# A transformer layer with delta-rule attention and sixteen experts: convolution weights folded on VectorE, a token-major experts' sum, table loads ahead, and a new order

**Trace summary.** How to read it: one execution, slowest core, us unless ns; L and a number is a source line. 1 busy time by engine, 2 the same in 40 slices (tenths; PEclk the granted TensorE clock), 3 DMA queues, 4 the chain that set the end, 5 groups by cost and what they waited for, 6 DMA issues and landing times.

```text
span 478.9 us, 15017 instructions
## 1 busy us (share of the span) xinstructions
PE 387.8 (81%) x6702; PEld 235.9 (49%) x6702; DVE 293.7 (61%) x923; ACT 162.0 (34%) x314; POOL 6.9 (1%) x13
## 2 busy tenths in 40 slices
PE   0897878978945699997997999989869999334992
PEld 0346864565934445644763455557445444023330
DVE  5673785136498914746888724678888432874543
ACT  2250103304621543065233432743331229233211
POOL 1000000000010000000010000000100000000000
PEclk9895898967886599898998999999997999755997
DMA  8870000600000033000000150000000000000000
GB/s 262 184 145 14 3 6 3 133 3 3 4 0 3 0 78 59 4 3 2 1 1 1 48 112 3 3 1 2 1 1 26 3 3 2 0 22 0 1 0 23
DMA packets 22104, 13.95 MB, mean 29 GB/s; under 512 B 7132, under 2 KB 20552, under 8 KB 21912
## 3 DMA queue, kind: packets, MB, share of 16 engines
q1 hardware_dynamic: 20968, 11.74, 10.9%
q10 hardware_dynamic: 1072, 1.25, 0.9%
HBM read 10.84 MB, written 2.15 MB: 27 GB/s over the span
## 4 chain that ended last, share of the span: by engine, by line
PE 62%; DVE 25%; ACT 7%; issue 4%; DMA 1%; ACTq 0%; DVEq 0%
PE PS L1350 47%; PE PS L1365 12%; PE PS L1371 3%; DVE SM L965 2%; DVE rs L770 2%; DVE rs L768 2%; DVE rs L769 2%; DVE x_all L797 1%; ACT x2n L451 1%; ACT L539 1%; DVE S L920 1%; ACT ysq L445 1%; DVE st L775 1%; DVE XV L906 1%; DMA x_all<-L_attn_hidden_states 1%
## 5 line engine op out<-in xcount | busy, mean ns | idle before, releaser
L1350 PE MATMUL PS<-x2T,w 128*128 128x512 f32 x128 | 70.5, 644 | 1.9 <-DVE ffn L1036 1.9
L1350 PE MATMUL PS<-xnT,wtap 128*128 128x512 f32 x96 | 49.7, 649 | 1.4 <-ACT xnT L427 1.4
L1365 PE MATMUL PS<-XV,sq 32*32 32x64 f32 (+1 forms) x2560 | 42.3, 221 | 10.5 <-DVE sq L909 8.9
L1365 PEld LDWEIGHTS PS<-XV,sq 32*32 32x32 f32 x2560 | 37.1, 115 | 21.7 <-DVE sq L909 12.4
L1350 PEld LDWEIGHTS PS<-toep,v 128*128 128x128 f32 (+1 forms) x288 | 38.7, 204 | 6.9 <-issue 4.8
L1350 PE MATMUL PS<-toep,v 128*128 128x128 f32 (+2 forms) x288 | 41.4, 293 | 0.0
L1350 PE MATMUL PS<-ffn,w 128*128 128x512 f32 x64 | 36.2, 665 | 6.3 <-DVE ffn L1050 6.3
L564 ACT ACTIVATE ffn<-PS 128x512 f32<-128x512 f32 x36 | 21.5, 597 | 44.5 <-PE PS L1350 41.6
L1050 DVE TENSOR_TENSOR ffn<-ffn,PS 128x512 f32<-128x512 f32 x36 | 24.6, 682 | 14.1 <-PE PS L1350 13.9
L500 ACT ACTIVATE u<-PS 128x64 f32<-128x64 f32 x32 | 7.2, 224 | 72.6 <-PE PS L1365 72.6
L920 DVE TENSOR_TENSOR S<-S,PS 128x64 f32<-128x64 f32 x32 | 6.9, 216 | 38.7 <-PE PS L1365 38.4
(11 more groups left out here) (184 smaller groups left out, 633.1 us busy)
## 6 DMA issues: line engine op xcount, KB each, us to landing
v<-v_phases SPq DMA_DIRECT2D x16, 288.0 KB, 4.8
x_all<-L_attn_hidden_states ACTq DMA_DIRECT2D x8, 128.0 KB, 5.6
toep<-fir_matrix SPq DMA_DIRECT2D x1, 1024.0 KB, 7.4
w<-L_ffn_W SPq DMA_DIRECT2D x4, 256.0 KB
v_phases<-vP SPq DMA_DIRECT2D x4, 256.0 KB, 2.7
out<-x_all SPq DMA_DIRECT2D x8, 128.0 KB, 2.0
toep<-fir_matrix SPq DMA_DIRECT2D x1, 512.0 KB, 7.4
w<-L_ffn_W SPq DMA_DIRECT2D x1, 512.0 KB
```

Source lines behind the costliest of these rows:

```text
L1350: return T.matmul(o, lhsT, rhs, start=start, stop=stop)
L1365: t = T.matmul(o[q, :], lhsT[q, :], rhs[q, :], start=start, stop=stop, tile_position=(32 * h, 32 * h))
```

**Starting point.**

| | before |
|---|---|
| time, median of 3 (lowest, highest) | 482.03 us (481.43, 482.74) |
| profiled execution, own time / span | 480.45 / 478.9 us |
| busy: TensorE, its weight loads, VectorE, ScalarE | 387.8, 235.9, 293.7, 162.0 us |
| chain that ended last: TensorE, VectorE, ScalarE | 62%, 25%, 7% |
| granted TensorE clock, mean | 0.877 |
| TensorE busy in 0 to 15 us / 400 to 450 us / 450 to 479 us | 4.20 / 27.28 / 20.41 us |

**Task.**

```python
# x: (2, 1024, 128); attention, then experts, each as x + layernorm(f(layernorm(x)))
q = silu(causal_dwconv(x @ w_q, conv_q_w))        # 4 taps, per channel; k and v alike
beta = sigmoid(x @ w_b)
...
A = einsum('bhnid,bhnjd->bhnij', kbc, kc)         # chunks of 32 tokens
sol = solve_triangular(eye + tril(A, -1), [vc, kbc])
...                                               # a scan over the chunks: 32 a sequence
u_adj = u_i - w_i @ S
out_i = q_i @ S + attn @ u_adj
S = S + k_i.T @ u_adj
...
streams = [fir1, fir3, fir7, fir15, fir31 of v, delta_out, v]
hmid = gelu([x, mean |streams|] @ gate_w1 + gate_b1)
wts = softplus(hmid @ gate_w2 + gate_b2) + 0.02   # normalised over the streams
o = rmsnorm(sum of the weighted streams) @ w_o
...
h = einsum('td,edh->teh', xf, W1)                 # 16 experts, top 2 by softmax
z = einsum('te,teh,ehd->td', cw, u * silu(g), W2)
ys = gated(xf @ Ws1) @ Ws2                        # the shared expert
out = z + ys
```

**Modification.** Weights: the taps come as rows broadcast to all partitions, and VectorE multiplies them with the untransposed weights; TensorE's turns, diagonals and products for this are gone, and only the router's matrix is still turned. The loads of these weights go out first. Norms: x's statistics of tiles 1 to 3 are taken in one pass. Experts: a unit's part of the sum is computed as four blocks of 128 tokens with the hidden layer as the stationary operand, token-major; the copy and the transposes behind it are gone. ScalarE: a one-column activation ahead of a function loads its table. The order of work on ScalarE, VectorE and TensorE is another one nearly everywhere.

```diff
-        diag = ffn[:, 0:3, :].rearrange("p i (t n) -> p i t n", t=4)
+        convrow = ffn[:, 0:3, :]
...
+        proj = [(convrow[:, i, :], w.rearrange("c k -> (c k)").partition_broadcast(128)) for i, w in ((2, conv_v), (1, conv_k), (0, conv_q))]
         early = [
-            (cst[:, :], consts[:, 0:C_HEAD]),
-            (convw[:, 0, :], conv_q), (convw[:, 1, :], conv_k), (convw[:, 2, :], conv_v),
             (wb_raw[:, :], w_b), (wg_raw[:, :], Wg),
...
         # SyncE's queue
+                for dst, src in proj:
+                    eng.dma_start(dst, src).then_inc(w_proj, 16)
+                eng.dma_start(cst[:, :], consts[:, 0:C_HEAD]).then_inc(w_cst, 16)
                 for dst, src in early:
...
         # ScalarE
+            def tables_of(function):
+
+                c = spare[0]
+                spare[0] += 1
+                eng.activation(aspare[:, c:c + 1], one[:, :], function)
...
-            def z_features(k):
-                eng.wait_ge(s["z_ps"], (PAIRS + 1) * (k + 1))
-                eng.activation(zT[:, :], bank(7), ACT.Copy).then_inc(s["zT_ready"], 1)
...
             gate_statistics(0)
+            tables_of(ACT.Gelu)
             gate(0, 0)
             gate(0, 1)
+            tables_of(ACT.Ln)
             softplus(0)
...
         # VectorE
-            for i in range(3):
-                for t in range(4):
-                    last = V.tensor_scalar(diag[:, i, t, :], ident, convw[:, i, t:t + 1], None, ALU.mult)
-            last.then_inc(wprep, 1)
-            eng.wait_ge(wprep_pe, 1)
-            V.tensor_copy(wrawT[:, :, :], bank(0)[:, 0:384].rearrange("p (i n) -> p i n", i=3))
-            V.tensor_copy(wgT[:, :], bank(0)[:, 384:400]).then_inc(wprep, 1)
-            for i in range(3):
-                eng.wait_ge(wprep_pe, 2 + i)
-                V.tensor_copy(wtap[:, i, :, :], bank(1 + i).rearrange("p (t n) -> p t n", t=4)).then_inc(wprep, 1)
+            eng.wait_ge(w_proj, W_PROJ)
+            for i in (2, 1, 0):
+                V.tensor_tensor(wtap[:, i, :, :], wraw[:, i, :].unsqueeze(1).to_broadcast([128, 4, 128]),
+                                convrow[:, i, :].rearrange("p (c t) -> p t c", t=4), ALU.mult).then_inc(wtap_ready, 1)
...
-            next_norm(1, 0)
-            next_norm(1, 1)
-            next_norm(2, 0)
-            next_norm(2, 1)
-            next_norm(3, 0)
+            router_turned()
             values_back(0)
-            late_weights()
+            rest_norm(0)
             betas_back(0)
-            centre_down()
+            rest_norm(1)
             inverse_norms(0)
+            late_weights()
             normalise(0)
+            centre_down()
...
         # TensorE
-            for i in range(3):
-                T.transpose(bank(0)[:, 128 * i:128 * i + 128], wraw[:, i, :], ident)
...
-            for i in range(3):
-                mm(bank(1 + i), wrawT[:, i, :], diag[:, i, :, :].rearrange("p t n -> p (t n)")).then_inc(wprep_pe, 1)
-            eng.wait_ge(wprep, 5)
...
-                mm(bank(7), w2[:, j - 1, :] if j else ws2[:, :], hT[:, ((PAIRS + 1) * k + j) % 2, :],
-                   start=j == 0, stop=j == PAIRS).then_inc(s["z_ps"], 1)
-
-            def expert_tokens(k):
-                eng.wait_ge(s["zT_ready"], k + 1)
-                transposes(4, lambda a: zT[:, 128 * a:128 * a + 128]).then_inc(s["yo_ps"], 1)
+                for a in range(A):
+                    t = mm(bank(7)[:, 128 * a:128 * a + 128], hT[:, ((PAIRS + 1) * k + j) % 2, 128 * a:128 * a + 128],
+                           w2[:, j - 1, :] if j else ws2[:, :], start=j == 0 and a == 0, stop=j == PAIRS and a == A - 1)
+                t.then_inc(s["z_ps"], 1)
...
             # tile 0's output: what fills it
             mixed_transposes(0)
-            level(1, 6)
+            x_transposes(2)
             output_projection(0)
-            level(1, 7)
-            level(1, 8)
+            projection(2, 2, (0, 1))
+            projection(2, 2, (2, 3))
+            projection(2, 1, (0, 1))
+            projection(2, 1, (2, 3))
             x2_transposes(0)
...
             # the last tile: what stands behind its logits
             logits(3)
-            expert_weights(2, 7)
-            expert_down(2, 6)
-            expert_gate(2, 8)
-            expert_up(2, 8)
-            expert_down(2, 7)
-            expert_weights(2, 8)
-            expert_down(2, 8)
-            expert_tokens(2)
-            mixed_transposes(3)
+            expert_weights(2, 6)
+            expert_up(2, 6)
+            expert_down(2, 5)
+            expert_down(2, 6)
+            expert_up(2, 7)
+            expert_gate(2, 7)
+            expert_weights(2, 7)
+            expert_gate(2, 8)
+            expert_down(2, 7)
+            expert_weights(2, 8)
+            expert_up(2, 8)
+            mixed_transposes(3)
+            expert_down(2, 8)
             output_projection(3)
```

More of the change, by code:

```diff
@@ L215, in bank @@
             return PS[:, 512 * i:512 * (i + n)]
+        w_cst = sem("w_cst")
+        w_proj = sem("w_proj")
         w_in = sem("w_in")
@@ L222, in build @@
         init = sem("init")
-        wprep_pe = sem("wprep_pe")
-        wprep = sem("wprep")
+        wtap_ready = sem("wtap_ready")
+        wb_ready = sem("wb_ready")
+        wg_ps = sem("wg_ps")
+        wgT_ready = sem("wgT_ready")
+        g2_ready = sem("g2_ready")
         toep_in = sem("toep_in")
@@ L306, in build @@
             h_ready      an expert's hidden layer
-            z_ps         an expert's part of the sum
-            zT_ready     the sum in SBUF
-            yo_ps        ... token-major, in PSUM
+            z_ps         an expert's part of the sum, token-major
             y_ready      the tile's result
@@ L413, in _ @@
                 if t == 0:
-                    for i, w in enumerate((w_q, w_k, w_v)):
-                        eng.dma_start(wraw[:, i, :], w).then_inc(w_in, 16)
+                    for i, w in ((2, w_v), (1, w_k), (0, w_q)):
+                        eng.dma_start(wraw[:, i, :], w).then_inc(w_proj, 16)
             eng.wait_ge(init, 4)
+            spare = [0]
+            def tables_of(function):
+                c = spare[0]
+                spare[0] += 1
+                eng.activation(aspare[:, c:c + 1], one[:, :], function)
+            tables_of(ACT.Silu)
             def tokens_to_features(k):
@@ L612, in _ @@
             o_features(0)
+            x_norm(3)
             y_squares(0)
+            tokens_to_features(2)
+            tables_of(ACT.Silu)
+            values(2)
             x1_norm(0)
+            values_by_phase(2)
+            silu_and_square(2, 0)
             x2_features(0)
+            tables_of(ACT.Exp)
             router_exp(0)
[L617 to L625, removed]
+            tables_of(ACT.Silu)
             betas(2)
             silu_and_square(2, 1)
-            scan_u(1, 3)
+            expert(0, 0)
+            scan_u(1, 0)
             expert(0, 1)
-            scan_u(1, 4)
+            scan_u(1, 1)
             norms_back(2)
             expert(0, 2)
+            scan_u(1, 2)
+            scan_u(1, 3)
+            expert(0, 3)
+            scan_u(1, 4)
             scan_u(1, 5)
+            expert(0, 4)
             scan_u(1, 6)
-            expert(0, 3)
+            expert(0, 5)
             scan_u(1, 7)
-            expert(0, 4)
             scan_out(1)
@@ L640, in _ @@
             gate_statistics(1)
+            tables_of(ACT.Gelu)
             gate(1, 0)
             gate(1, 1)
+            tables_of(ACT.Silu)
+            expert(0, 6)
+            tables_of(ACT.Ln)
             softplus(1)
-            expert(0, 5)
             fir_out(2, 0)
             fir_out(2, 1)
+            fir_out(2, 2)
+            fir_out(2, 3)
             mix_square(1)
-            expert(0, 6)
-            fir_out(2, 2)
+            v_stream(2)
+            tables_of(ACT.Silu)
@@ L650, in _ @@
+            expert(0, 7)
             o_features(1)
-            expert(0, 7)
             y_squares(1)
-            fir_out(2, 3)
-            v_stream(2)
+            tokens_to_features(3)
             expert(0, 8)
             x1_norm(1)
+            values(3)
             x2_features(1)
+            values_by_phase(3)
+            silu_and_square(3, 0)
+            tables_of(ACT.Exp)
             router_exp(1)
-            z_features(0)
+            tables_of(ACT.Silu)
+            betas(3)
@@ L675, in _ @@
+            scan_u(2, 3)
+            expert(1, 2)
+            scan_u(2, 4)
+            scan_u(2, 5)
             scan_u(2, 6)
-            norms_back(3)
+            expert(1, 3)
             scan_u(2, 7)
+            expert(1, 4)
             scan_out(2)
-            expert(1, 2)
             delta_stream(2)
             gate_statistics(2)
+            tables_of(ACT.Gelu)
             gate(2, 0)
             gate(2, 1)
-            expert(1, 3)
+            tables_of(ACT.Ln)
             softplus(2)
-            expert(1, 4)
+            tables_of(ACT.Silu)
@@ L687, in _ @@
```

(290 more changed lines are left out.)

503 lines of the change are left out of this document (213 added, 290 removed).

**Predicted.** Where the change acts, the prediction took the kernel as bound by TensorE and the few places where it has nothing to do. 482 - 7.5 - 7 - 4 - 1.3 = 462 us, plus 2 us, gave 464 us, range 452 to 477 us.

**After the run.** Faster: a run takes 4.2% less time than it did.

The kernel after takes 461.31 us (median of 4, 460.23 to 463.22) against 481.73 us measured beside it: a ratio of 0.9577, with a 95% interval of 0.9542 to 0.9613, or 20.4 us less. The profiled executions stand at 478.9 us before and 461.7 us after, 17.2 us apart; the one after was the longest of its four. Single executions more than 1.5% longer than the fastest of the same kernel are left out of all times and ratios.

The account below looks back on a forecast made before the run.

Parts of the forecast that it names:

- Tile 0's idle, filled: TensorE's wait for the experts' input, 10.0 us, taken as tile 0's: tile 2's projections fill it, 7 us won.
- scans that lose their filler: Scans losing the projections as filler and meeting expert products on VectorE: 2 us added.
- The weight fold: At the start, VectorE's product from broadcast rows lets projections begin from about 12 us instead of 19.76 us: 7.5 us less.
- The last tile: In the last tile, roughly four more of tile 2's expert products, about 1.1 us each, lie behind the logits: 4 us less.
- The later tiles: Tiles after tile 0: no gain of their own was forecast beyond the 4 us in the last tile.
- The token-major sum: At the end, the sum's copy and four transposes go, about 1.3 us less; four short products cost 1.15 us against 1.13 us.
- Table loads ahead: On ScalarE, table loads ahead move work off waits but remove none; softplus still changes tables inside; no gain counted.
- The way to the other side: Each of 24 later scan steps waits on VectorE for an expert product, 17 us: 490 us; chance of slower 0.08.

**Why the prediction was right, and which of its steps were not.**

The forecast was 464 us and the kernel takes 461.3, a ratio of 0.9577. The main cause is the new order, above all in TensorE's program around tile 0's output: the projections of tile 2 now run while VectorE mixes, normalises and adds tile 0, and are no longer in tile 1's scan. From tile 0's scan result to tile 1's the kernel needs 12.0 us less (98.16 to 86.18 us) out of 17.2 us between the two profiled executions. Some 3 us of this the new order has paid beforehand, since it does the start of tile 1's elimination ahead of this stretch: with the old weight fold in the new order tile 0's scan result comes at 111.03 us, 3.2 us later than in the kernel before, and tile 1's at 196.86 us, 9.1 us earlier. About 9 us are therefore the stretch's own. With those projections put back into the scan the kernel took 480.9 us, a ratio of 0.9976: nothing of the gain was left, though about 3.4 us of that were waits of the experiment's own and the experts' products stayed in the scan too. With everything new but the weight fold it took 464.4 us, a ratio of 0.9670, so most of the gain does not need the fold.

- **Tile 0's idle, filled (forecast 7 us).** Right in mechanism, somewhat too small, and read from the wrong line. The wait of 10.0 us that the forecast took for tile 0's belongs to the last tile, and is 10.0 us in both kernels. Tile 0's was 8.2 us and has gone. What the forecast left out is the second half: the scan that loses the projections was nearly all TensorE work (44.20 of 45.33 us busy), so it gets shorter by 10.4 us, while the stretch that takes them in stays about as long (52.83 and 51.20 us): VectorE's chain sets most of its length, and in the kernel after its result is ready at 155.77 us, 1.0 us before TensorE turns to it. The 2 us that the forecast added for scans that lose their filler therefore had the wrong sign here. The clock helps: in the scan it was granted 0.89 before and 1.00 after.

  The Trainium skill, "TensorE: Matmul & The Clock Gate", section "Part 1: The HAM clock gate", says that TensorE's clock is gated by how busy it has been; these stretches agree in direction: 0.84 in the scan behind a wait of 10.0 us with the projections put back, 1.00 behind the filled stretch.

- **The weight fold (forecast 7.5 us).** The start was oversized and the condition was missed. The first projection comes 5.6 us earlier, at 14.14 us instead of 12: x itself lands at 6.26 instead of 4.94 us, behind more loads (with the old fold and its loads put back, at 4.6 us). And 1.3 of the 5.6 us are a table load of ScalarE's that now stands ahead. With the fold alone, in the old order, the kernel took 480.2 us, a ratio of 0.9983 with an interval that holds 1: VectorE then waits until 27.52 us for weights that it prepares ahead of k's and q's norms. With the old fold in the new order, which puts the norms first, the kernel took 464.4 us, a ratio of 0.9670, about 4.5 us over the kernel after. So the fold is worth some 4.5 us, but only in the new order. The forecast treated the two as separate terms of a sum.

- **The last tile (forecast 4 us).** Right in size, in another place. Between the logits and the mixed streams' transposes TensorE now does 12.12 us of work instead of 7.55, and that stretch takes the same time (19.10 and 18.88 us). The gain falls ahead of the logits, where those 4.6 us are missing; behind them nothing is won (74.6 us to the end before, 74.35 us after). With five of the pieces put back ahead of the logits the kernel took 464.5 us, by its ratio (0.9661) about 4 us more, with intervals that touch.

- **The later tiles (forecast nothing beyond the 4 us).** Tile 3's projections were moved out of tile 2's scan in the same way, but there tile 1's experts took their place: from tile 1's experts' input on the scan took 41.7 us before and 41.8 us after, and from tile 1's scan result to tile 2's the kernel loses 2.3 us (90.88 to 93.16 us). The return comes a tile later. From tile 2's experts' input to tile 3's scan result the kernel took 46.12 us before and 39.73 us after, and 34.66 us in the variant with the old fold, at a granted clock of 0.94 instead of 0.77; the last steps of tile 3's elimination are now done ahead of this stretch. No run undid this part alone, so its share of the gain is read from the traces and not shown by an experiment.

- **The token-major sum (forecast 1.3 us).** The copy and the transposes at the end are 1.35 us and gone, and the down products cost the same (1.16 against 1.13 us), as forecast. With the feature-major sum put back the kernel took 467.5 us, about 6 us more; the rest of that lies in tile 2's scan at a lower granted clock (0.86, against 1.00 in the kernel after and in two other variants). That points to the turn, but one trace does not settle it.

- **Table loads ahead (forecast nothing).** Not contradicted by the times: without them the kernel took 461.9 us, a ratio of 0.9618, whose interval overlaps that of the kernel after. At the start one of them does count: without it the first projection begins at 16.06 us, behind a load of 1.28 us, and tile 0's scan result comes 3.2 us later. Each softplus still has two loads of 1.28 us on the chain, one for the exponential and one for the logarithm, though the logarithm's table had been loaded ahead. The Trainium skill, "ScalarE: Activation LUTs", section "Table sets: the hidden batching unit", names a set that holds both functions; by that one load of the two could go. The traces show that this program does not get it, and no run tried it.

- **The way to the other side (scan steps stretched by expert products, 490 us) did not come.** From the weight rows of the experts of tiles 0, 1 and 2 to the end of the next tile's scan it took 37.3, 33.0 and 37.2 us before and 27.8, 33.0 and 29.3 us after: no scan got longer.

The terms undone one at a time (the fold, tile 2's projections, the sum, the table loads, the five expert pieces) cost 4.5, 19, 6, 2 and 4 us, far more than the 20 us that all bring together. They do not add: an undo in a filled program also makes new waits and a lower clock. The only closed account is that of TensorE in the two profiled executions: 7.7 us less busy, of which 5.66 us are the fold's (6.96 to 1.30 us ahead of the first projection), and 9.5 us less idle. That the forecast's sum came within 3 us is therefore partly luck: the fold was put 3 us too high, tile 0's stretch about 2 us too low, and neither tile 2's loss of 2.3 us nor all of tile 3's return was in it.

**What to carry to other kernels.**

Fill a wait that another engine's chain sets with work taken out of a stretch that is full: here the first stayed about as long and the second got 10.4 us shorter. Where other work moved into the place that came free, as in tile 2's scan, that stretch stayed as long. Before an earlier start is counted as a gain, follow it on every engine's program to the next thing that it has to wait for in order: a load that lands at a fixed time swallows the lead unless the work behind it is put ahead. When a wait is priced from a total, look up by stretch which occurrence is the long one.

**What the runs showed of the hardware.**

TensorE's clock added to the worth of the order. After the stretch of tile 0 with its wait of 8.2 us the granted clock was 0.62 from 160.66 to 168.70 us in the kernel before; in the kernel after it was 1.00 from 158.12 to 193.10 us. The levels are 1.2 and 2.4 GHz, so for part of these 8.04 us the products ran at the lower one. A single profiled execution can also hold a low stretch that another lacks: in tile 3's scan the kernel after had 0.77 over 39.73 us, and its variant with the old fold 0.94 over 34.66 us:

```profile
338.89:373.55 34.66, 31.48 (x727) 18.93 (x726) 16.37 (x69) 9.41 (x28) 0.00 (x0) 0.94 0.03 10
```

The 5.1 us between the two outweigh the 4.3 us by which the variant lagged up to there, so its profiled span (461.5 us) is no longer than that of the kernel after while its timed runs are slower.
